# Attention: the second quarter of two tiles in four joined in PSUM by accumulated transposes, and keys stored by token block

### What does this kernel compute?

```python
q1 = _heads(x @ q1_w.T, B, S)   # k1, q2, k2, v alike
attn1 = jax.nn.softmax(jnp.einsum('bhqd,bhkd->bhqk', q1, k1) / scale, axis=-1)
attn2 = jax.nn.softmax(jnp.einsum('bhqd,bhkd->bhqk', q2, k2) / scale, axis=-1)
out = jnp.einsum('bhqk,bhkd->bhqd', attn1 - lam * attn2, v)
out = out.transpose(0, 2, 1, 3).reshape(B, S, D_MODEL) @ o_w.T
```

### Which lines change?

In tiles 1 and 3 of each four, the transfer now adds only the second half of the tile. The second quarter is scaled but not added in memory: `turn` 1 transposes `p[t][0]` and then `p[t][1]` into the same PSUM region, four matmuls more, and the wait for the transfer moves to `turn` 2. The first quarter is added on GpSimd as before. Separately, `kd` is laid out by token block, so that a key load reads runs of 512 elements (2 KB), and each of the four key loads is split in two by score map.

```diff
-                        dst = (qd, kd)[m % 2][:, bass.ds(b * (H * DH) + ft * P, P), m // 2, bass.ds(c * BLK, BLK)]
-                        sp.dma_start(dst.rearrange("s p t -> p s t"), both[...]).then_inc(out_slot[n % SLOTS], 16)
+                        if m % 2 == 0:
+                            dst = qd[:, bass.ds(b * (H * DH) + ft * P, P), m // 2, bass.ds(c * BLK, BLK)].rearrange("s p t -> p s t")
+                        else:
+                            dst = kd[:, bass.ds(blk, 1), ft * P:(ft + 1) * P, m // 2, :].rearrange("s o p t -> p (s o) t")
+                        sp.dma_start(dst, both[:, n % SLOTS, :, :].bitcast(F32)).then_inc(out_slot[n % SLOTS], 16)
...
+DOUBLE = (1, 3)
...
             def load_k(head, part, dup):
                 r = part * 64 + dup * DH
-                sp.dma_start(k[r:r + DH, bass.ds(head % 2, 1), :, :].bitcast(F32).rearrange("p o m t -> p (o m) t"),
-                             kd[part, bass.ds(head * DH, DH), :, :]).then_inc(k_in, 16)
+                for m in range(2):
+                    sp.dma_start(k[r:r + DH, bass.ds(head % 2, 1), m, :].bitcast(F32).rearrange("p o (c t) -> p (o c) t", c=BPB),
+                                 kd[part, bass.ds(head // H * BPB, BPB), bass.ds(head % H * DH, DH), m, :].rearrange("c d t -> d c t"))\
+                      .then_inc(k_in, 16)
...
                 if n == 0:
                     pe.wait_ge(joined, i * 4 + t + 1)
-                elif n == 1:
+                elif n == (2 if t in DOUBLE else 1):
                     pe.wait_ge(summed[t], i * 16 + 16)
...
                 for c in range(4):
                     at = (4 * n + c) * P
-                    last = pe.transpose(p_t[n % 2][:, c, :], p[t][0][:, at:at + P], ident[:, :])
+                    twice = n == 1 and t in DOUBLE
+                    last = pe.matmul(p_t[n % 2][:, c, :], p[t][0][:, at:at + P], ident[:, :], start=True, stop=not twice, is_transpose=True)
+                    if twice:
+                        last = pe.matmul(p_t[n % 2][:, c, :], p[t][1][:, at:at + P], ident[:, :], start=False, stop=True,
+                                         is_transpose=True)
...
-                pool.tensor_scalar(p[t][1][:, SENT:S], p[t][1][:, SENT:S], coef[:, t:t + 1], 1.0, ALU.mult, ALU.mult).then_inc(scaled, 1)
-                pool.tensor_scalar(p[t][1][:, 0:SENT], p[t][1][:, 0:SENT], coef[:, t:t + 1], 1.0, ALU.mult, ALU.mult).then_inc(scaled, 1)
+                near, far = (slice(0, HALF), slice(HALF, S)) if t in DOUBLE else (slice(0, S // 4), slice(S // 4, S))
+                g0 = slice(0, S // 4)
+                pool.tensor_scalar(p[t][1][:, far], p[t][1][:, far], coef[:, t:t + 1], 1.0, ALU.mult, ALU.mult).then_inc(scaled, 1)
+                pool.tensor_scalar(p[t][1][:, near], p[t][1][:, near], coef[:, t:t + 1], 1.0, ALU.mult, ALU.mult).then_inc(scaled, 1)
...
-                pool.dma_start(p[t][0][:, SENT:S], p[t][1][:, SENT:S], accum_op=ALU.add).then_inc(summed[t], 16)
+                pool.dma_start(p[t][0][:, far], p[t][1][:, far], accum_op=ALU.add).then_inc(summed[t], 16)
                 pool.wait_ge(scaled, 2 * n + 2)
-                pool.tensor_tensor(p[t][0][:, 0:SENT], p[t][0][:, 0:SENT], p[t][1][:, 0:SENT], ALU.add).then_inc(joined, 1)
+                pool.tensor_tensor(p[t][0][:, g0], p[t][0][:, g0], p[t][1][:, g0], ALU.add).then_inc(joined, 1)
...
-    kd = dram("kd", [2, B * H * DH, 2, S])
+    kd = dram("kd", [2, NBLK, H * DH, 2, BLK])
```

More of the change, by code:

```diff
@@ L168, in _ @@
                         sp.wait_ge(lo_ready, blk * NG + n + 1)
-                        dst = (qd, kd)[m % 2][:, bass.ds(b * (H * DH) + ft * P, P), m // 2, bass.ds(c * BLK, BLK)]
-                        sp.dma_start(dst.rearrange("s p t -> p s t"), both[:, n % SLOTS, :, :].bitcast(F32)).then_inc(out_slot[n % SLOTS], 16)
+                        if m % 2 == 0:
[3 more added lines that the diff above has]
+                        sp.dma_start(dst, both[:, n % SLOTS, :, :].bitcast(F32)).then_inc(out_slot[n % SLOTS], 16)
                     sp.wait_ge(v_ready, blk * TPB + 2 * TPB)
@@ L492 @@
 DVE_READS = [(t, 0) for t in range(TPB)]
-SENT = S // 4
+DOUBLE = (1, 3)
 ACT_READS = [(t, n) for t in range(TPB) for n in range(4) if (t, n) not in DVE_READS]
@@ L626, in half @@
                     if t == 0:
-                        pe.wait_ge(k_in, (i // BPB) * 64 + 64)
+                        pe.wait_ge(k_in, (i // BPB) * 128 + 128)
                 if not isinstance(i, int) or i or t or n >= 2:
```

### What does the profiler show before the change?

The page is one execution under the profiler, slowest core; times in us unless marked ns, Lnnn a source line. Parts: engine busy times, 40 slices in busy tenths (PEclk is TensorE's granted clock), DMA queues, the critical chain, the costliest instruction groups (busy, mean ns, idle before and its releaser), DMA issues. The chain is left out here.

```text
span 4966.3 us, 109545 instructions
## 1 busy us (share of the span) xinstructions
PE 4446.7 (90%) x31568; PEld 3292.9 (66%) x31568; DVE 3465.0 (70%) x7046; ACT 3304.9 (67%) x4730; POOL 2621.7 (53%) x3291
## 2 busy tenths in 40 slices
PE   8999788888888888888888888888897999999998
PEld 6888555555555555555556555555566999998766
DVE  4444599899888998899989998999895322221115
ACT  3333599889898998899989998999895111111111
POOL 2222477777777777777777777777772000000110
PEclk9999899999999999999999999999999999998999
DMA  7665688878888888888888888888875001004977
GB/s 277 204 203 195 156 171 173 181 161 172 166 180 170 169 173 176 174 171 169 180 171 170 174 177 177 167 172 177 179 155 140 34 30 38 34 30 142 282 219 279
DMA packets 492335, 815.48 MB, mean 164 GB/s; under 512 B 131315, under 2 KB 339187, under 8 KB 486144
## 3 DMA queue, kind: packets, MB, share of 16 engines
q0 software_dynamic: 89984, 423.99, 42.5%
q1 hardware_dynamic: 381184, 365.72, 26.3%
q10 hardware_dynamic: 21120, 25.17, 1.5%
HBM read 281.50 MB, written 160.71 MB: 89 GB/s over the span
## 5 line engine op out<-in xcount | busy, mean ns | idle before, releaser
L719 ACT ACTIVATE attend_p<-attend_p,attend_nmax 128x2048 f32<-128x2048 f32 x1024 | 2062.2, 2014 | 123.8 <-DVE attend_p L753 122.5
L651 PE MATMUL attend_p_t<-attend_ident,attend_p 128*128 128x128 f32 x8192 | 1311.1, 283 | 336.9 <-ACT attend_aT L710 210.7
L651 PEld LDWEIGHTS attend_p_t<-attend_ident,attend_p 128*128 128x128 f32 x8192 | 953.0, 142 | 929.3 <-issue 396.3
L632 PE MATMUL attend_p_s<-attend_k,attend_q 128*128 (+1 forms) x4096 | 1483.7, 444 | 31.8 <-DMA attend_q<-qd 21.5
L753 DVE TENSOR_SCALAR_CACHE_REDUCE attend_p<-attend_p_s,attend_low 128x1024 f32<-128x1024 f32 x1024 | 1310.2, 1279 | 73.9 <-PE attend_p_s L632 43.5
L753 DVE TENSOR_SCALAR_CACHE_REDUCE attend_p<-attend_p_s 128x1024 f32<-128x1024 f32 x1024 | 1244.9, 1216 | 77.3 <-PE attend_p_s L632 76.0
L710 ACT ACTIVATE attend_aT<-attend_p_t 128x512 f32<-128x512 f32 x1536 | 869.0, 598 | 212.4 <-PE attend_p_t L651 212.1
L820 POOL TENSOR_SCALAR attend_p<-attend_p,attend_coef 128x1536 f32<-128x1536 f32 x512 | 794.7, 1552 | 107.5 <-POOL attend_coef L817 107.5
L826 POOL TENSOR_TENSOR attend_p<-attend_p 128x512 f32<-128x512 f32 x512 | 805.1, 1572 | 0.0
L632 PEld LDWEIGHTS attend_p_s<-attend_k,attend_q 128*128 128x128 f32 x4096 | 633.7, 194 | 80.4 <-issue 36.1
L662 PE MATMUL attend_p_o<-attend_aT,attend_v 128*32 128x256 f32 x8192 | 570.4, 397 | 73.4 <-DMA attend_v<-vd 72.5
(11 more groups left out here) (167 smaller groups left out, 6356.6 us busy)
## 6 DMA issues: line engine op xcount, KB each, us to landing
attend_p<-attend_p POOLq DMA_DIRECT2D x512, 768.0 KB, 6.1
attend_k<-kd SPq DMA_DIRECT2D x128, 512.0 KB, 8.7
attend_q<-qd SPq DMA_DIRECT2D x2048, 32.0 KB, 3.0
qd<-project_both SPq DMA_DIRECT2D x64, 512.0 KB, 3.5
kd<-project_both SPq DMA_DIRECT2D x64, 512.0 KB, 2.8
experts_ewg<-in_wge SPq DMA_DIRECT2D x32, 704.0 KB, 6.4
experts_ewu<-in_wue SPq DMA_DIRECT2D x32, 704.0 KB, 7.9
shared_sxT<-xnt_d SPq DMA_DIRECT2D x16, 1024.0 KB, 4.8
```

What stands on the lines that cost most here:

```text
L632: last = pe.matmul(p_s[n % 2][:, c * 512:(c + 1) * 512], q[t][:, n // 2, :], k[:, bass.ds((i // BPB) % 2, 1), n // 2, at:at + 512].rearran ...
L651: last = pe.transpose(p_t[n % 2][:, c, :], p[t][0][:, at:at + P], ident[:, :])
L719: act.activation(p[t][m][:, :], p[t][m][:, :], ACT.Exp, bias=nmax[:, t, m:m + 1], scale=-1.0, accum_out=sums[:, t, m:m + 1]).then_inc(expd, 1)
```

### What were the times without the change?

| | before |
|---|---|
| median of 3 runs | 4951.27 us |
| profiled execution / its span | 4967.96 us / 4966.3 us |
| TensorE (PE) busy, whole span | 4446.7 us, 90% |
| VectorE (DVE) busy | 3465.0 us, 70% |
| ScalarE (ACT) busy | 3304.9 us, 67% |
| GpSimd (POOL) busy | 2621.7 us, 53% |
| adding transfers of `attend_p` | x512, 768.0 KB each, 6.1 us from issue to landing |
| key loads | x128, 512.0 KB each, 8.7 us |
| query loads | x2048, 32.0 KB each, 3.0 us |

### Did it help?

The edit saved 1.7% of the run time.

The changed kernel takes 4869.73 us, the median of 4 runs (4864.94 to 4873.35), against 4955.56 us for the kernel before in the same comparison. The ratio is 0.9826, with an interval of 0.9805 to 0.9848: 86 us faster.

What follows compares the result with a forecast made beforehand. VectorE was taken to set attention's pace away from the key loads, with full DMA engines slowing it where keys and values load. The sum was 4951 - 64 - 45 + 25, about 4867 us, range 4780 to 4965 us.

Steps and rivals of the forecast that it cites:

- The waits for the adding transfer: Where a head's next keys and values load: TensorE's waits for the adding transfer shrink, some 2 us per head, 64 us.
- Short key runs: In the key loads: breaking them into short runs should leave the adding transfers more of the DMA engines; no separate size.
- The values: Queued behind the keys: about a sixth less traffic lands them sooner, returning a quarter of the 5.6 us, 45 us.
- The extra transposes: Four more in 256 tiles, 0.6 us at most each time, partly hidden by slack; charged 0.1 us each, 25 us.
- Slower: Transposes cost VectorE 79 us in 256 tiles, values land later behind slowed keys: about 5000 us; slower by over 0.5%, chance 0.14.

### Why was the prediction right, and where its terms were wrong?

The forecast was 4867 us, with 0.71 for faster by over 0.5%; the kernel took 4869.7 us. It was added up from 64 us for the waits for the adding transfer, 45 us for the values and a charge of 25 us for the extra transposes. That the total is so close is partly luck: the first term held, the second came back smaller and by another way, and the third was not paid at all, so that two misses of opposite sign stand in one sum.

The main cause of the gain is the changed joins, in the stretch where a head's next keys and values are loaded. With the joins changed and the key layout left as it was, the kernel took 4871.9 us, all of the gain; with the key layout alone 4965.8 us, against 4958.9 us before. Away from the key loads two tiles took 11.5 us before and after, so that stretch is where the time came from. Of what the joins change, the bytes are the largest part that was priced: moved again, they cost 34 us.

**The waits for the adding transfer** were forecast to give back 2 us per head, 64 us. That step held. TensorE waited for it 3.7 us per head before and 0.8 after (73.1 and 17.4 us in 2000 us). The time from one head's first key load to the next one's is called the head's period. In heads where TensorE's 16 products with the values ran at full rate behind their wait, it fell from 99.1 us (6 heads) to 96.9 us (24 heads), 2.2 us per head or 70 us over 32 heads.

**Short key runs** were named as a second reason why these waits shrink. That reason was wrong: with the new key layout and the old joins the waits stayed at 71.6 us in 2000 us, against 73.1. The Trainium skill, page "DMA: Bandwidth & Descriptors", section "Queues, rings and completion order", says that each DMA engine takes turns between queues and drains a whole packet before it switches, by which shorter key runs could have let the adding transfers through sooner. In this kernel that bought no time that the runs show. What counted was how much is moved: with 256 KB moved again in every second tile, by a second transfer behind the first, the waits for the first rose to 46.0 us in 2000 us and the kernel took 4923.0 us, where the same with 8 KB had waits of 16.7 us and took 4888.9.

**The values** were forecast to land sooner and give back 45 us. They did land sooner, on average 6.2 us after their issue instead of 7.9. The step that failed is the one from there to the wait: TensorE, held up less by the adding transfers, also reached the products that need the values sooner, 3.9 us after the issue instead of 5.5. So the wait between the two stayed as long, 2.5 us on average before and 2.4 after.

What came back here was TensorE's clock. The 16 products behind that wait took over 1.3 us (some or all of them at the lower clock level) in 23 of 29 heads before and in 6 of 30 after. A head with such slow products took 100.7 us against 99.1 before, and 98.6 against 96.9 after, so about 1.7 us. The share fell by 0.59, which over 32 heads is 0.59 * 1.7 * 32 = 32 us.

A likely reason, not shown for a single head, is the idle time ahead of the products. Before, in 26 of 29 heads a wait for the adding transfer, 1.4 us on average, ended 3 to 6 us ahead of them; after, only 16 of 30 heads had one there, and it took 0.4 us. In the 8 us ahead of the products TensorE was idle for 3.8 us before and 3.3 after, and 3.7 with the bytes moved again, where 23 of 30 heads were slow. But within the changed kernel the slow heads idled no longer than the others (3.2 and 3.3 us). And with TensorE's wait for the transfer moved back by one group the idle time was 3.2 us too, yet 13 of 30 heads were slow, and the kernel took 4883.0 us, 13 us more than the change.

The two terms, 70 + 32 = 102 us, split up the 3.1 us by which the average period fell (99 us over 32 heads); they do not check it. The traced executions differ by the same 99 us (spans 4966.3 and 4867.1), but the timed ones by 86: the traced execution of the kernel before was slower than any of its timed runs in the comparison. So the terms are some us too large.

**The extra transposes** were charged with 25 us. They cost nothing that these runs can tell: without them the kernel took 4869.3 us (4863.4 to 4876.4), with them 4869.7. The step that failed is the one from VectorE's wait to the time. The wait came about as forecast (0.26 us in a tile, and 38.2 us in 2000 with the extra transposes against 6.5 without), but away from the key loads two tiles took 11.5 us in every kernel traced, the one before included (a quarter of the distance over four output stores, one store for two tiles). Busy for 9.75 of 10 us did not make VectorE the engine whose every wait counts; ScalarE was busy for 9.74 in the same window. How the pace stays the same although VectorE waits is not shown. The Trainium skill, page "TensorE: Matmul & The Clock Gate", part 4 "PE-mode transpose", gives about 275 ns for a 128x128 transpose in bf16 inside a kernel; the rows here, in f32, show 0.27 us for one, and starts 0.11 us apart.

**Slower**, through transposes that cost VectorE 79 us and values that land later behind slowed keys, did not come about (and 4951 + 79 would be 5030 us, not the 5000 that stood there). The new key layout alone did lengthen the landing of the values from 7.7 to 8.3 us (median), but with fewer bytes beside it they landed in 6.3 us, and there it did not slow them: with the changed joins and the old layout it took 6.9.

**What stays open:** with all the bytes moved again the kernel was still 36 us faster than before. Three things that the joins change were still in it. TensorE's later wait was worth 11 to 14 us where it was taken out alone. The awaited transfer is shorter (4.8 us to landing instead of 6.0), and it is issued sooner, since GpSimd scales its 1024 columns in 1.12 us where 1536 take 1.55. No run separates these two.

### What carries over to other kernels?

Where a stage repeats a stretch with full DMA engines, price a change by the traffic it takes out of that stretch and by the waits there, not by the stage's average. Where waits of the matrix engine stand close together, look at the clock level at which the work behind the last one starts: here it cost a head about 1.7 us, and shortening the first wait changed how many heads paid it, though not the second wait. Data that lands sooner shortens a wait only if the engine that needs it does not come sooner too. An engine that is 97% busy next to another equally busy one may still have slack at a given wait: take out the suspected delay and time the kernel before charging for it.

### What did the runs show of the hardware that was not expected?

- About four waits for the adding transfer, 3.7 us together, and the wait for the values held TensorE up in a head before; the products behind the last one took 1.93 us at the lower level (1.2 GHz) or 1.07 us at the upper one (2.4 GHz). Heads whose products took over 1.3 us, by kernel: 27 of 30 with the key layout alone (4965.8 us), 23 of 29 before (4958.9), 23 of 30 with the bytes moved again (4923.0), 13 of 30 with the wait moved back (4883.0), 8 of 30 with the 8 KB transfer (4888.9), 5 or 6 of 29 or 30 with the joins (4869 to 4872).
- The same wait did not always give the same level: after the change, a head with 2.42 us in front of the products was slow and others with 2.42 us were not. Slow heads came in strings: after the change five of the six followed one another.
- The control with the 8 KB transfer differs from the change by 0.2 us in the head's period, but its first key load comes at 555.2 us instead of 535.7: in its trace the projection stage, whose code is the same, was granted a mean clock of 0.95 between 20 and 530 us, against 0.99. So part of its 19 us over the change lies outside attention.
